# Softmax normalisation on GpSimd: a one-tensor multiply with a per-partition scalar in place of a two-tensor multiply

## What was changed

The multiply reads the same buffer and writes it in place, as before. The reciprocal of the row sum, one number per partition, was given as a second tensor, a 128x1 column broadcast over 1024 elements. It is now given as the scalar operand of a one-tensor instruction. The waits and the semaphore are the same.

```diff
                 pool.wait_ge(inv_ready, n + 1)
                 pr = probs[n % PBUFS]
-                nc.gpsimd.tensor_tensor(pr[:], pr[:], inv_sum[:, n:n + 1].to_broadcast([P, N]),
-                                        ALU.mult).then_inc(probs_ready, 1)
+                nc.gpsimd.tensor_scalar(pr[:], pr[:], inv_sum[:, n:n + 1], None, ALU.mult).then_inc(probs_ready, 1)
```

## The program it belongs to

```python
# layer 0
q, k, v = x @ wq + bq, x @ wk + bk, x @ wv + bv
attn = softmax(q @ k.T * c ** -0.5)        # per image: 1024 x 1024
x = (attn @ v) @ wp + bp + x
# layer 1
h = group_norm(x, gamma, beta)             # 32 groups
q, v, k = split(h @ w_qkv + b_qkv, 3)
attn = softmax(scale * (q @ k.T))
out = (attn @ v) @ w_out + b_out + x
```

## Where the time went without the edit

| what | value |
|---|---|
| time, median of 3 runs | 312.46 us (311.77 to 312.47) |
| span of the profiled execution | 310.9 us |
| TensorE matmul, busy | 290.2 us (93%) |
| VectorE, busy | 250.8 us (81%) |
| ScalarE, busy | 190.6 us (61%) |
| GpSimd, busy | 154.6 us (50%) |
| GpSimd's normalising multiply, 64 of them | 121.3 us, mean 1896 ns |
| the chain that ended last | PE 74%, DVE 20%, POOL 2% |

### Profiler output for the unedited kernel

How to read it: one execution, slowest core, us unless ns; L and a number is a source line. 1 busy time by engine, 2 the same in 40 slices (tenths; PEclk the granted TensorE clock), 3 DMA queues, 4 the chain that set the end, 5 groups by cost and what they waited for, 6 DMA issues and landing times.

```text
span 310.9 us, 4365 instructions
## 1 busy us (share of the span) xinstructions
PE 290.2 (93%) x1582; PEld 242.4 (78%) x1582; DVE 250.8 (81%) x411; ACT 190.6 (61%) x348; POOL 154.6 (50%) x99
## 2 busy tenths in 40 slices
PE   4999999999999975978999998979999999999995
PEld 3678888888888854865888886758888888888885
DVE  3679787887779999999877889999967687786742
ACT  3599777868587535455656764516765676556551
POOL 5299764857665642352553544432444424444420
PEclk9999999999999996899999999979999999999999
DMA  6101110100000000000000000001010001001012
GB/s 187 17 0 36 33 36 2 34 0 2 1 2 0 0 2 1 1 0 2 0 0 2 0 0 2 0 0 35 3 34 2 17 17 36 0 0 36 0 36 67
DMA packets 10708, 5.00 MB, mean 16 GB/s; under 512 B 1728, under 2 KB 10688, under 8 KB 10688
## 3 DMA queue, kind: packets, MB, share of 16 engines
q1 hardware_dynamic: 10480, 4.66, 5.5%
q10 hardware_dynamic: 144, 0.07, 0.1%
q0 software_dynamic: 64, 0.00, 0.0%
HBM read 2.63 MB, written 2.10 MB: 15 GB/s over the span
## 4 chain that ended last, share of the span: by engine, by line
PE 74%; DVE 20%; ACT 2%; POOL 2%; DMA 1%; issue 1%; DVEq 0%; ACTq 0%
PE y L816 23%; PE scores L776 23%; PE pT L791 15%; PE aux L753 6%; DVE neg_max L655 4%; DVE pT_lo L668 3%; DVE newton L500 2%; PE aux L734 2%; PE aux L730 2%; DVE guess L561 1%; POOL probs L387 1%; PE aux L698 1%; DVE wk_hi L581 1%; DVE dev_sq L550 1%; ACT probs L471 1%; DMA x_in<-in_x_dram 1%
## 5 line engine op out<-in xcount | busy, mean ns | idle before, releaser
L387 POOL TENSOR_TENSOR probs<-probs,inv_sum 128x1024 f32<-128x1024 f32 x64 | 121.3, 1896 | 137.3 <-DVE inv_sum L673 137.2
L655 DVE TENSOR_REDUCE neg_max<-scores 128x1 f32<-128x1024 f32 x64 | 78.0, 1219 | 21.7 <-PE scores L776 21.4
L668 DVE TENSOR_TENSOR pT_lo<-pT,pT_hi 128x512 fp32r<-128x512 f32 x128 | 81.9, 682 | 7.0 <-ACT pT_hi L465 6.9
L471 ACT ACTIVATE probs<-scores,neg_max 128x1024 f32<-128x1024 f32 x64 | 72.0, 1124 | 20.3 <-DVE neg_max L655 20.1
L465 ACT ACTIVATE pT_hi<-pT 128x512 fp32r<-128x512 f32 x128 | 69.2, 596 | 18.1 <-PE pT L791 18.0
L791 PE MATMUL pT<-ident,probs 128*128 128x128 f32 x512 | 66.7, 273 | 2.0 <-DVE pT_lo L668 1.5
L791 PEld LDWEIGHTS pT<-ident,probs 128*128 128x128 f32 x512 | 59.0, 141 | 9.0 <-issue 1.9
L816 PE MATMUL y<-pT_hi,v_hi 128*128 128x512 f32 (+1 forms) x128 | 55.4, 433 | 5.2 <-DVE r L606 2.8
L776 PE MATMUL scores<-k_hi,q_hi 128*128 128x512 f32 x128 | 52.2, 408 | 0.1
L776 PE MATMUL scores<-k_lo,q_hi 128*128 128x512 f32 x128 | 50.7, 396 | 0.1
L776 PE MATMUL scores<-k_hi,q_lo 128*128 128x512 f32 x128 | 50.6, 395 | 0.0
(11 more groups left out here) (147 smaller groups left out, 309.1 us busy)
## 6 DMA issues: line engine op xcount, KB each, us to landing
x_in<-in_x_dram SPq DMA_DIRECT2D x8, 256.0 KB, 3.0
out_dram<-o_tok SPq DMA_DIRECT2D x7, 256.0 KB, 2.3
out_dram<-o_tok SPq DMA_DIRECT2D x2, 128.0 KB, 1.8
w_in<-in_L_conv_w_qkv_dram SPq DMA_DIRECT2D x1, 192.0 KB, 3.0
w_in<-in_L_conv_wq_dram ACTq DMA_DIRECT2D x1, 64.0 KB, 2.6
w_in<-in_L_conv_wk_dram SPq DMA_DIRECT2D x1, 64.0 KB, 3.3
w_in<-in_L_conv_wv_dram SPq DMA_DIRECT2D x1, 64.0 KB, 2.8
w_in<-in_L_conv_wp_dram SPq DMA_DIRECT2D x1, 64.0 KB, 2.6
```

The costliest lines, as they stand in the source:

```text
L387: nc.gpsimd.tensor_tensor(pr[:], pr[:], inv_sum[:, n:n + 1].to_broadcast([P, N]), ALU.mult).then_inc(probs_ready, 1)
L471: nc.scalar.activation(probs[n % PBUFS][:], scores[n % 2][:], ACT.Exp, bias=neg_max[:, n:n + 1], accum_out=row_sum[:, n:n + 1]).then_inc(e ...
L655: nc.vector.tensor_reduce(neg_max[:, n:n + 1], scores[n % 2][:], AX.X, ALU.max, negate=True).then_inc(max_ready, 1)
L668: nc.vector.tensor_tensor(pT_lo[g % 2][:, rows, cols], pT[half][:], pT_hi[g % 2][:, rows, cols].bitcast(F32), ALU.subtract).then_inc(pT_lo ...
```

## Expected

The prediction took TensorE, busy 93% of the span, to bound the kernel around the change. Its sum was 312.46 minus 0 to 0.5 us, giving 312.1 us with a range of 311.1 to 313.1 us.

## On the chip

Change in run time: -3.1%.

The kernel went from 312.47 us (311.77 to 312.76, 4 runs) to 302.46 us (301.8 to 302.8, 4 runs): a ratio of 0.969, 95% interval 0.9673 to 0.9707, so 3% faster. Forecast was 312.1 us, no change. The profiled execution's span fell from 310.9 to 300.6 us.

The account below looks back on a forecast made before the run.

Parts of the forecast that it names:

- That GpSimd sets no pace: Normalisation multiply on GpSimd, 1893 ns at the median, 64 times: idle 137.2 us before it, almost none of it on the path.
- That one stream less makes the multiply shorter: GpSimd's multiply: two data streams become one, so about 1.0 to 1.5 us each, 25 to 58 us less busy time.
- That TensorE's 0.5 us in the first slots goes: First slots: a multiply 0.4 to 0.9 us shorter ends before TensorE's transposes, so 0.5 us goes unless VectorE's row maximum takes it.
- this case, which it gave a small chance: One-tensor form about 3 us: first three tiles about 1 us later each, about 315 us; slower by over 0.3% had chance 0.12.
- The slack behind it: Middle of the kernel: product ready about 2 us before TensorE; only a multiply over 4 us would be felt in every slot.
- That the clock needs no term: Whole kernel: the prediction's sum has no term for TensorE's clock, only 0 to 0.5 us of TensorE's wait for GpSimd.

## Afterwards

### Why the prediction was wrong

**That GpSimd sets no pace.** The forecast was 312.1 us, no change; the kernel went from 312.47 to 302.46 us. The prediction took GpSimd to be off the path, since TensorE waits for it for only 0.5 us, and took the change to touch nothing but the length of its multiply. That step failed. GpSimd's multiply held up VectorE without any semaphore between them, the one-tensor form for a shorter time than the two-tensor form, and that is the cause of the measured outcome.

In two stages, where VectorE also computes the group norm of the second layer and the weights scaled by it (11 of the kernel's 64 slots, one slot for each block of 128 query rows), VectorE runs a series of small operations on SBUF tensors, and a series is released at the same moment as a multiply. Beside the two-tensor multiply of 1.89 us, an operation on 128x2 elements took 1.83 to 1.91 us; alone it takes 0.16 or 0.17 us. Beside the one-tensor multiply, though that lasts about 2.9 us, the hold ended 1.12 to 1.27 us after the multiply's start in ten of the 11 slots and at 1.52 us in the last. The two stages became 8.87 and 4.63 us shorter for it, and the first slots 3.9 us longer, because there TensorE waits for the longer multiply.

With the one-tensor form in the 11 slots of these stages alone the kernel took 298.98 us against 312.06; with it everywhere else 316.09; with the old multiply everywhere, only started behind VectorE's small operations in the 11 slots, 293.59. With the old multiply and a memset of 0.95 us behind it in the 11 slots, the product was as late as in the one-tensor form and VectorE was still held up: 310.77 us, so lateness is not the cause. Such a hold is no wait in the profile: it stands as the busy time of the one held up. It could have been read from the trace of before, where the mean of `guess`, an operation on two elements per partition, was 1908 ns and that of a GpSimd multiply 1896.

The Trainium skill, page "SBUF — State Buffer", section "Who interferes with whom", has this rule: VectorE and GpSimd share one pair of SBUF ports; a VectorE instruction with two SBUF inputs contends for it with a GpSimd instruction that reads SBUF, and a VectorE instruction in a 2-port mode contends with GpSimd, where the first to issue has the pair for the whole instruction and the other is fully blocked. The traces agree for the two-tensor multiply: `dev_sq`, with two SBUF inputs, took 1.83 us beside it, and `guess`, with one tensor input, 1.91 us, though no trace shows whether `guess` ran in a 2-port mode. They agree for the memset, which reads nothing: `spread`, with two SBUF inputs, ran in 0.16 us beside it. For the one-tensor multiply the trace differs: the hold ended 1.15 us into 2.87 us, and the measurement decides.

**That one stream less makes the multiply shorter.** The one-tensor multiply was put at 1.0 to 1.5 us and measured 2.85 us. GpSimd's busy time in it was to fall by 25 to 58 us (57, by 121.3 us less 64 multiplies of 1.0 us) and rose by 61.2 us, from 121.3 to 182.5. The estimate had nothing behind it but the count of streams, and that does not set the time: the two-tensor form of the same 1024 elements takes 1.89 us. The page "GPSIMD Engine Reference" of the Trainium skill, section "Engine selection", calls one-input operations on GpSimd roughly line-rate; this multiply does not agree, at 2854 ns for 1024 elements where VectorE's reduction of 1024, the nearest row of that engine, takes 1218.

**That TensorE's 0.5 us in the first slots goes.** In the kernel before TensorE waits for GpSimd once, for 0.5 us, ahead of the transposes of the second block, and a shorter multiply was to end that wait. The multiply became longer and the wait grew to 4.2 us: 1.05, 1.46 and 0.89 us ahead of the first three tiles' transposes and 0.76 us ahead of the fifth's. For this case, which it gave a small chance, the prediction had the mechanism right: a multiply of about 3 us was to cost about 1 us in each of the first three tiles, which makes about 315 us for the kernel, and be hidden after that. The first slots lost 3.9 us; with the one-tensor form only outside the group-norm stages the kernel took 316.09 us, 4.0 us above the one before, and no later slot of that kernel changed its length by more than about 0.1 us. The slack behind it was there too: in the kernel before, from the seventh block on, every product was ready at least 1.87 us before its transposes, and the multiply grew by 0.96 us.

**That the clock needs no term.** The prediction had none for TensorE's clock. In the kernel before, a stretch of 10 us in which TensorE was busy for 6.65 us was followed by one with a mean granted clock of 0.68, between the full 2.4 GHz and the level of 1.2 GHz. The changed kernel held 1.00 in both. TensorE was busy for 5.0 us less and idle for 5.3 us less. The clock follows what was done in the group-norm stages: in the profiled executions its mean was 0.983 before, 1.000 with the change, 0.998 with it in the slots of these stages alone, 0.999 with the multiply started behind VectorE, and 0.988 with it everywhere but in these slots. How much the clock gave by itself was not separated. Thirteen runs of the kernel before allow an estimate: the six with a mean clock of 0.983 or 0.984 took 312.55 us on average and the six with 0.987 or 0.988 took 311.80. Carried on to 1.000 at that slope, the clock would be worth about 3 of the 10 us. That is a long way to carry it, and it still leaves most of the gain to the time that VectorE was held up.

The Trainium skill, page "TensorE: Matmul & The Clock Gate", Part 1, says that the clock gate follows how busy TensorE has been recently and passes either half or all of the pulses. The traces agree: the clock fell behind the stretch with 6.65 us busy in 10, and stayed full behind the one with 8.91.

### What to carry to other kernels

Look through the groups for instructions whose mean is far above what their size needs, above all where the mean equals the length of another engine's instruction: that can be a hold that no list of waits shows. Where a multiply on GpSimd has 2 us of slack, starting it behind VectorE's short SBUF operations is worth a try; in this kernel a wait in 11 slots, with no change to any instruction, was worth 18.5 us, more than the 10 us of the change studied. Price a new form of an instruction on GpSimd by a run and not by the number of its operands. A new form can help in one stage and cost in another: here it was better in 11 slots than in all 64, 298.98 against 302.46 us.

### What was unexpected of the hardware

- GpSimd's multiply of 128x1024 float32 by a per-partition scalar takes 2854 ns in the one-tensor form and 1896 ns in the two-tensor form with a broadcast operand.
- The one-tensor form held VectorE's operations mostly from about 0.2 to 1.15 us after its start: `guess`, begun with it, took 0.17 us, `rstd`, begun 0.19 us into it, was held until 1.15 us, and what began later ran at full speed. It was not always so: in one slot an operation begun 0.02 us into the multiply was held (`wk_hi`, 1.17 us), and in another the one held was begun 0.40 us into it and ended at 1.52 us (`wq_lo`). What GpSimd does in the remaining 1.7 us was not tried.
- VectorE's operations with an input in PSUM were not seen held: `qb` took 0.21 us in the middle of a two-tensor multiply. From the kernel with the multiply started behind the small operations (`aux` lies in PSUM):

```profile
122.76 1.89 POOL L393 TENSOR_TENSOR probs<-probs,inv_sum 128x1024 f32<-128x1024 f32 x1 [2.50 <-DVE wk_lo L592]
...
123.66 0.21 DVE L578 TENSOR_SCALAR qb<-aux,bqs 128x2 f32<-128x2 f32 x1
```

- A GpSimd memset of 0.95 us let an operation with two SBUF inputs pass in 0.16 us, and held one with a single tensor input and a scalar until its own end, by this line of VectorE and this one of GpSimd (`rstd` takes 0.17 us alone):

```profile
112.77 0.98 DVE L573 TENSOR_SCALAR rstd<-guess 128x2 int32<-128x2 int32 x1
...
112.77 0.95 POOL L394 MEMSET filler<- 128x1024 f32 x1
```
